# Edge attention of a four-layer graph network: which engine makes the two pick masks

**Profiler page.** The page is one execution under the profiler, slowest core; times in us unless marked ns, Lnnn a source line. Parts: engine busy times, 40 slices in busy tenths (PEclk is TensorE's granted clock), DMA queues, the critical chain, the costliest instruction groups (busy, mean ns, idle before and its releaser), DMA issues. The chain is left out here.

```text
span 6401.2 us, 79024 instructions
## 1 busy us (share of the span) xinstructions
PE 4230.8 (66%) x24756; PEld 3684.5 (58%) x24756; DVE 3787.0 (59%) x8243; ACT 1669.6 (26%) x2155; POOL 3024.5 (47%) x2769
## 2 busy tenths in 40 slices
PE   0115788888563999952888882567839796279864
PEld 0114666666343888841767662564539696277864
DVE  7873888888414554451888883530078686743434
ACT  2312333333212221200222220111126464512211
POOL 0004777777554777302888864437437373330000
PEclk9557999898775999975798995778969897688977
DMA  9303555555402222113777762003212121001100
GB/s 107 4 16 124 179 180 178 180 178 177 125 8 60 56 60 63 33 37 108 228 234 235 246 216 59 16 30 102 71 46 78 57 77 42 14 5 62 62 9 27
DMA packets 544882, 606.11 MB, mean 95 GB/s; under 512 B 257025, under 2 KB 456877, under 8 KB 543214
## 3 DMA queue, kind: packets, MB, share of 16 engines
q1 hardware_dynamic: 400793, 340.34, 19.8%
q0 software_dynamic: 143808, 262.13, 13.8%
HBM read 409.18 MB, written 212.53 MB: 97 GB/s over the span
## 5 line engine op out<-in xcount | busy, mean ns | idle before, releaser
L636 POOL DMA_INDIRECT dense<-copies,cell x784 | 880.9, 1124 | 580.1 <-POOLq L100 324.7
L1295 POOL DMA_INDIRECT m_got<-mB,m_at x392 | 415.2, 1059 | 133.4 <-issue 133.4
L960 POOL DMA_INDIRECT t_trec<-natural,edge x392 | 399.9, 1020 | 161.9 <-issue 119.2
L1295 POOL DMA_INDIRECT m_got<-mA,m_at x392 | 403.6, 1030 | 133.1 <-issue 122.5
L1470 PE MATMUL m_prod<-m_W,m_xT 128*128 128x256 f32 x1568 | 390.8, 392 | 0.0
L1470 PEld LDWEIGHTS m_prod<-m_W,m_xT 128*128 128x128 f32 x1568 | 281.7, 189 | 77.7 <-issue 47.3
L1812 PE MATMUL t_hp<-t_T,t_w1l 128*128 128x320 f32 x1280 | 292.7, 316 | 26.4 <-DVE t_c2b L1745 24.4
L2230 POOL DMA_INDIRECT a_got<-aKV,idx x256 | 262.5, 1026 | 76.7 <-issue 75.8
L1729 DVE CAST t_hidl<-t_hid 128x640 fp32r<-128x640 f32 x160 | 86.0, 538 | 346.7 <-ACT t_hid L1860 345.0
L1424 ACT ACTIVATE m_act<-m_pre 128x1024 f32<-128x1024 f32 x98 | 103.6, 1057 | 671.0 <-DVE m_pre L1362 671.0
L1460 PE MATMUL m_tp<-ident,m_xn 128*128 128x128 f32 x784 | 131.2, 323 | 219.1 <-DVE m_xn L1402 218.5
(11 more groups left out here) (769 smaller groups left out, 14195.8 us busy)
## 6 DMA issues: line engine op xcount, KB each, us to landing
sums<-a_out SPq DMA_DIRECT2D x49, 1088.0 KB
sums<-m_out SPq DMA_DIRECT2D x98, 512.0 KB, 3.7
dense<-m_blank SPq DMA_DIRECT2D x196, 195.3 KB
s_w<-in_L_ffn_w SPq DMA_DIRECT2D x16, 1024.0 KB
g1b_count<-dense SPq DMA_DIRECT2D x75, 183.1 KB
g2b_count<-dense SPq DMA_DIRECT2D x75, 183.1 KB
rec<-t_trec POOLq DMA_DIRECT2D x28, 476.0 KB, 5.5
dense<-copies,cell POOLq DMA_INDIRECT x784
```

The source lines that it names most:

```text
L636: pool.indirect_dma_start(K.dense[k], bass.IndirectOffsetOnAxis(ap=K.cell[k][:, t:t + 1], axis=0), K.copies[:, t:t + 1], None, bounds_chec ...
L960: pool.indirect_dma_start(self.got[slot][:, j, :], None, self.K.natural, bass.IndirectOffsetOnAxis(ap=self.K.edge[:, t:t + 1], axis=0)).th ...
L1295: pool.indirect_dma_start(got[slot][m][:, j, :], None, tables[m], bass.IndirectOffsetOnAxis(ap=at[slot][:, j, c:c + 1], axis=0)).then_inc( ...
```

**Old kernel.**

| what | us |
|---|---|
| median of 3 runs (lowest, highest) | 6407.44 (6397.16, 6429.24) |
| profiled execution, its span | 6402.98, 6401.2 |
| attention stage, about | 3040 to 3840 of the span |
| VectorE waiting for TensorE's expansion in it (L2426) | 61.7 + 35.7 |
| TensorE waiting for GpSimd's mask in it (L2296) | 1.7, once |
| one gather of GpSimd (L2230), and the issue time ahead of it | 1.03 + 0.30 |
| one scatter of GpSimd (L636), and the issue time ahead of it | 1.15 + 0.24 |
| one weighing multiply of VectorE (L2451): shortest, median, longest | 0.68, 0.69, 2.08 |

**Computes.**

```python
q = (xn @ Wq + bq).reshape(n, H, DH)          # H = 8 heads, DH = 32
k = (xn @ Wk + bk).reshape(n, H, DH)
v = (xn @ Wv + bv).reshape(n, H, DH)
ep = ef @ We + be
scores = jnp.einsum('ehd,ehd->eh', q[dst], k[src] + ep[:, None, :]) * scale
scores = scores * ew[:, None]
m = jax.ops.segment_max(scores, dst, num_segments=n)
ex = jnp.exp(scores - m[dst])
s = jax.ops.segment_sum(ex, dst, num_segments=n)
attn = ex / s[dst]
out = jax.ops.segment_sum(attn[:, :, None] * v[src], dst, num_segments=n)
```

**Modification.** Both masks are made by VectorE, one after the other, and one semaphore tells TensorE of both. GpSimd keeps the gathers and the scatters; the semaphore `picked_far`, its waits on three engines, and GpSimd's wait for the tables and for `qx_ready` are gone. A gather of GpSimd is then held only by `weighed`, two batches back.

```diff
-        we_in, column_ready, picked_far = S.sem("we"), S.sem("co"), S.sem("pf")
+        we_in, column_ready = S.sem("we"), S.sem("co")
...
             def _(pool):
...
-                pool.wait_ge(column_ready, 2)
...
-                    pool.wait_ge(tables_in[b % 3], 16 * (W + 1) * (b // 3 + 1))
-                    await_(pool, qx_ready, QT * b)
-                    pool.tensor_scalar(pick[1][:, :], rel[b % 3][:, :], column[:, 1:2], None, ALU.is_equal).then_inc(picked_far, 1)
                     if b >= 3:
                         scatter_pairs(K, pool, side[0], min(last, first + (b - 3) * each), min(last, first + (b - 2) * each))
...
                     await_(sp, masked, b - 2)
-                    await_(sp, picked_far, b - 2)
...
                     if q == 0:
                         pe.wait_ge(picked, b + 1)
-                        pe.wait_ge(picked_far, b + 1)
...
                 def picks(b):
                     dve.wait_ge(tables_in[b % 3], 16 * (W + 1) * (b // 3 + 1))
                     await_(dve, qx_ready, QT * b)
-                    dve.tensor_scalar(pick[0][:, :], rel[b % 3][:, :], column[:, 0:1], None, ALU.is_equal).then_inc(picked, 1)
+                    for h in range(2):
+                        ins = dve.tensor_scalar(pick[h][:, :], rel[b % 3][:, :], column[:, h:h + 1], None, ALU.is_equal)
+                    ins.then_inc(picked, 1)
```

**Estimate beforehand.** GpSimd, through contention, was taken to bound batches with scatters, and VectorE with its wait for TensorE the others. 16 us gained less 8 lost gave about 8 us faster: 6399 us, between 6380 and 6426.

**Effect.** New time over old: 0.9976, so close to no change.

| | before | after |
|---|---|---|
| median of 22 runs each (lowest, highest), us | 6407.88 (6388.63, 6429.24) | 6393.68 (6377.84, 6406.68) |
| ratio after to before, 95% interval | | 0.9976 (0.9967 to 0.9985) |
| profiled execution, us | 6402.98 | 6403.11 |
| first to last key addition (L2409, after: L2405), 48 batch lengths, us | 3812.88 - 3046.51 = 766.4 | 3805.74 - 3045.89 = 759.9 |
| mean batch with scatters (key additions 5 to 35), us | 16.33 | 15.89 |

The change is faster by 0.24%: about 15 us of 6408, with an interval of 10 to 21 us. The batch lengths above are differences of start times of key additions in the two timelines, as in the earlier trace rows.

A forecast was written before the change was run, and what follows sets the result against it.

The forecast's parts named there:

- With scatters GpSimd's full queue sets the pace, through the collision: Attention batches with scatters: GpSimd's gapless 16.3 us queue sets the pace; its mask slows VectorE's weighing multiply, costing 1.4 us.
- The second mask lies on VectorE's chain and costs 0.7 us a batch: Between the scores and the next key addition: the mask moved to VectorE adds about 0.7 us in every batch.
- Without scatters GpSimd's mask costs 0.25 us, which comes back: Attention batches without scatters, 15.25 us long: removing contention from GpSimd's mask returns perhaps 0.25 us to VectorE.
- VectorE alone sets the new pace: Attention stage after the change: VectorE's batch is 15.7 us in both regimes; GpSimd, at about 13.3 us, no longer counts.
- The sum: Attention stage: 32 batches with scatters gain 0.5 us each, 16 us; the other 17 lose 0.45 each, 8 us.
- The strongest way to the other side: VectorE's time lost to GpSimd's mask is off its path, so 49 x 0.7 = 34 us are added, 6441 us.

**Why the prediction came true.**

The forecast was 8 us less, 6399 us, within 0.5%; the measured median is 6393.68 us, 0.24% less. The main cause of the outcome is a gain and a loss in the attention stage that nearly cancel. The gain: GpSimd's queue (eight gathers, a mask of 2.87 us, two scatters) set the length of the batches with scatters, 16.33 us on average, and without its mask it doesn't; they take 15.89. The loss: VectorE's second mask lengthens the batches without scatters from 15.33 to 15.94 us.

- *With scatters GpSimd's full queue sets the pace, through the collision.* Shown. With the 64 scatters issued in another stage the kernel before needs 738.9 us for the stage instead of 766.4, with GpSimd still making its mask; with three scatters a batch in place of two it takes 17.43 us a batch instead of 16.33. Hardly anything waits for GpSimd in these batches: VectorE's instructions get longer until it has fallen back to GpSimd's pace. In the kernel before, a weighing multiply took 2.07 us instead of 0.69; with three scatters it was the scores and VectorE's own mask, by 2.0 us on average. The Trainium skill, GPSIMD Engine Reference, Key points, says that GpSimd shares its SBUF interfaces with VectorE, with contention against instructions in a 2-port performance mode or with two SBUF inputs. The traces agree: the multiply and the scaling have two SBUF inputs, and the reduction, with one, kept its 2.27 us although GpSimd's mask ran from 3412.74 to 3415.62:

```profile
3414.35 2.27 DVE L2434 TENSOR_REDUCE a_dots<-a_got 128x64 f32<-128x2048 f32 x1
```

VectorE's mask has one tensor input and was stretched too; that it ran in a 2-port mode would fit, and no run here shows the mode. The sum of 16.3 us for GpSimd's queue takes the mask at the 2.88 us of these batches; 3.06 is its mean over the whole stage, and would give 16.5.
- *The second mask lies on VectorE's chain and costs 0.7 us a batch.* Nearly. With that mask made by nobody, a batch of the kernel after is 0.54 us shorter with scatters and 0.66 us without, 27.5 us in the stage or 0.57 us a batch.
- *Without scatters GpSimd's mask costs 0.25 us, which comes back.* This term was mis-sized. The stretch is there: where GpSimd has room its mask makes the four weighing multiplies of a batch 0.27 us longer. But VectorE is then idle for 0.13 us less. The stage takes 738.9 us with GpSimd's mask and the scatters elsewhere, and 732.4 with the mask made by nobody (the scatters in place, which cost nothing once GpSimd waits: 759.9 against 759.6 us): 6.5 us, or 0.14 a batch. The starting length was low as well: 15.25 us is one batch, and the mean is 15.33. So the new batch is 15.9 us, not 15.7.
- *VectorE alone sets the new pace.* It doesn't in every batch. After the change the lengths run from 15.5 to 16.5 us, with the wait for the third quarter of the expansion. In the batch from 3281.67 to 3297.17 that wait is 1.76 us, and the expansion ran at full clock; in the one from 3329.19 to 3345.61 it is 2.68 us, at the lower clock. The kernel after, in two stretches of these batches (granted clock third from the end):

```profile
3288.00:3290.00 2.00, 1.93 (x13) 1.69 (x14) 0.24 (x2) 0.41 (x2) 1.48 (x2) 1.00 1.09 344
3336.00:3339.00 3.00, 3.00 (x16) 2.90 (x15) 0.79 (x2) 0.50 (x2) 2.39 (x3) 0.53 1.08 344
```

- *The sum.* The prediction had 16 us gained in 32 batches and 8 lost in the other 17. Added up batch by batch, the 32 batches with scatters gained 14.6 us. The 13 batches behind them lost 8.3 us (0.64 each, not 0.45), and the 3 ahead of them changed by 0.2, so the 8 us came out by luck: too many batches at too low a price. The stage is 6.5 us shorter between its first and last key addition. With the scatters moved as well, where there is nothing to gain, the stage gets 20.7 us longer by the same change.
- *Open:* the whole is 15 us faster (10 to 21), the stage only 6.5 in the two profiled executions, so the forecast of 8 us fits the stage better than the whole. In the other kernels the whole followed the stage: 31 us less for 27.5, 35 less for 34.0, 15 more for 13.1, 27 more for 31.1. With the scatters moved, the kernel after has the same stage (759.6 us) and its whole is only 8 us below that of the kernel before (0 to 15). The rest of 3 us or more beyond the stage isn't explained. One later stage takes 64.6 us in the profiled execution before and 73.1 after, as TensorE's clock rises later in it, so an execution's whole can be 8 us off for a reason outside the attention stage. The 22 executions of the kernel after lie in two bunches, ten from 6378 to 6387 us and eleven from 6396 to 6407, with one between them; the profiled one, 6403.11, is of the upper bunch. What sets the bunch was not profiled.

The strongest way to the other side, 34 us in full because the time lost to GpSimd's mask isn't on the path, shows in part once GpSimd has room: there the change costs 20.7 us in the stage.

**What to carry to other kernels.**

A queue that has no gap can set the pace of a loop with nobody waiting for it: look for instructions of another engine that take two or three times their median, and add up the queue before taking them for a fixed cost. Moving work off such a queue gains only up to where the next chain begins, here 0.4 us of a mask of 2.9 us, and it costs in every batch where the queue had room (0.6 us here). Before moving work between engines, see whether something else in the full queue can go to a stage where that engine is idle: moving the 64 scatters and leaving the mask alone gained 31 us, twice as much as the change.

**What the runs showed of the hardware that was not expected.**

- The collision goes both ways. A gather issue of GpSimd took 1.94 us after the change, where it takes 0.95, when VectorE's instruction that writes the tile `a_same` from two SBUF inputs (3413.16, 1.21 us) started 0.1 us before it; with GpSimd's mask kept as well it was 1.74 us. It holds over all 2744 gathers of this stage in the seven profiled kernels. The 93 that start within 0.1 us of `a_same` took 1.93 to 2.08 us, the 34 that start about 1.0 us behind its start 1.04 to 1.14, and those that start outside it 0.94 to 1.47, with a median of 0.95. All 152 gathers over 1.5 us start between 0.02 us ahead of its start and 0.51 us behind it. The lengths are as if a gather that starts while `a_same` runs waited for its end. No run took `a_same` away to test it. The Trainium skill, DMA: Bandwidth & Descriptors, SWDGE vs HWDGE vs iDMA, says that GpSimd writes its descriptor rings in SBUF, and that VectorE locks it out of there in 2-port mode; the instruction seen here is one with two inputs.
- The victim moves. GpSimd's mask of 2.87 us stretched a weighing multiply by 1.4 us in the kernel before. With three scatters a batch it stretched VectorE's mask from 0.75 to 2.28 us and a scaling of 64 elements per partition from 0.22 to 0.49 or 1.19. Where it starts while the first three weighing multiplies run, they keep their 1.89 us (once 1.92) and GpSimd's mask itself takes up to 3.6 us.
